# A two-layer graph network: ten closing chunks of plain float32 are rounded and split like the others

**Trace summary.** How to read it: one execution, slowest core, us unless ns; L and a number is a source line. 1 busy time by engine, 2 the same in 40 slices (tenths; PEclk the granted TensorE clock), 3 DMA queues, 4 the chain that set the end, 5 groups by cost and what they waited for, 6 DMA issues and landing times.

```text
span 1449.4 us, 16816 instructions
## 1 busy us (share of the span) xinstructions
PE 1439.4 (99%) x6450; PEld 1187.0 (82%) x6450; DVE 1052.4 (73%) x1032; ACT 871.3 (60%) x916; POOL 0.2 (0%) x4
## 2 busy tenths in 40 slices
PE   9999999999999999999999999999999999999998
PEld 7888888888888888888888888888888888888776
DVE  6888877777777777767676667667667567667886
ACT  5777766666655555556555555545545455556785
POOL 0000000000000000000000000000000000000000
PEclk9999999999999999999999999999999999999999
DMA  9999999889888888888888888888887788988994
GB/s 371 355 387 343 344 350 319 306 319 328 300 287 304 292 302 289 284 283 286 280 280 277 267 278 278 262 268 278 259 269 264 254 257 280 327 304 310 339 353 167
DMA packets 122335, 431.23 MB, mean 298 GB/s; under 512 B 13840, under 2 KB 14224, under 8 KB 122256
## 3 DMA queue, kind: packets, MB, share of 16 engines
q1 hardware_dynamic: 122112, 430.10, 86.5%
q10 hardware_dynamic: 144, 0.07, 0.0%
HBM read 425.92 MB, written 4.19 MB: 297 GB/s over the span
## 4 chain that ended last, share of the span: by engine, by line
PE 99%; DVE 0%; DMA 0%; ACT 0%; issue 0%; ACTq 0%
PE one L563 16%; PE one L565 16%; PE one L567 16%; PE again L563 9%; PE again L567 9%; PE again L565 9%; PE two L565 7%; PE two L563 7%; PE two L567 7%; PE again L559 1%; PE small L585 1%; PE small L574 1%; PE one L594 0%; DMA w_sb<-w 0%; PE one L559 0%; DVE a_lo L416 0%
## 5 line engine op out<-in xcount | busy, mean ns | idle before, releaser
L416 DVE TENSOR_TENSOR a_lo<-a_raw,a_hi 128x1024 fp32r<-128x1024 f32 x775 | 941.9, 1223 | 355.1 <-ACT a_hi L326 312.9
L326 ACT CAST a_hi<-a_raw 128x1024 fp32r<-128x1024 f32 x775 | 810.6, 1050 | 524.6 <-PE two L567 371.7
L563 PE MATMUL one<-a_hi,y_lo 128*128 128x512 f32 x1012 | 396.3, 392 | 1.3 <-DVE a_lo L416 1.3
L565 PE MATMUL one<-a_hi,y_hi 128*128 128x512 f32 x1012 | 393.8, 389 | 0.0
L567 PE MATMUL one<-a_lo,y_hi 128*128 128x512 f32 x1012 | 393.8, 389 | 0.0
L563 PEld LDWEIGHTS one<-a_hi,y_lo 128*128 128x128 f32 x1012 | 190.0, 188 | 40.5 <-issue 2.1
L567 PEld LDWEIGHTS one<-a_lo,y_hi 128*128 128x128 f32 x1012 | 189.9, 188 | 39.5
L565 PEld LDWEIGHTS one<-a_hi,y_hi 128*128 128x128 f32 x1012 | 190.1, 188 | 38.4
L563 PE MATMUL again<-a_hi,z_lo 128*128 128x512 f32 x538 | 214.9, 399 | 0.1
L567 PE MATMUL again<-a_lo,z_hi 128*128 128x512 f32 x538 | 209.6, 390 | 0.0
L565 PE MATMUL again<-a_hi,z_hi 128*128 128x512 f32 x538 | 209.4, 389 | 0.0
(11 more groups left out here) (66 smaller groups left out, 307.8 us busy)
## 6 DMA issues: line engine op xcount, KB each, us to landing
a_raw<-a_t SPq DMA_DIRECT2D x787, 512.0 KB, 5.1
side<-x_t SPq DMA_DIRECT2D x16, 256.0 KB, 8.2
x_again<-x_t SPq DMA_DIRECT2D x16, 256.0 KB, 4.3
out<-side SPq DMA_DIRECT2D x16, 256.0 KB, 5.5
z_lo_place<-a_t SPq DMA_DIRECT2D x6, 512.0 KB, 7.1
y_hi_place<-a_t SPq DMA_DIRECT2D x3, 512.0 KB, 6.4
w_sb<-w ACTq DMA_DIRECT2D x1, 64.0 KB, 3.6
w_sb<-w SPq DMA_DIRECT2D x1, 64.0 KB, 4.8
```

The lines of the kernel that those rows point to most:

```text
L326: nc.scalar.copy(hi(n), raw(n)).then_inc(a_hi_made, 1)
L416: nc.vector.tensor_tensor(lo(n), raw(n), hi(n), ALU.subtract).then_inc(a_lo_made, 1)
L563: nc.tensor.matmul(total(s), lo_of[:, c.kb, k], hi(n)[:, t, :], start=begins, stop=False, skip_group_check=goes_on)
L565: nc.tensor.matmul(total(s), hi_of[:, c.kb, k], hi(n)[:, t, :], start=False, stop=False, skip_group_check=goes_on)
```

**Old kernel.**

| what | value |
|---|---|
| time, median of 3 (lowest to highest) | 1451.41 us (1451.12 to 1451.65) |
| profiled execution: its own time | 1451.21 us |
| profiled execution: span | 1449.4 us |
| PE (TensorE matmul) busy | 1439.4 us, 99% |
| DVE (VectorE) busy | 1052.4 us, 73% |
| ACT (ScalarE) busy | 871.3 us, 60% |
| stretch 1400 to 1425 us, in the closing stage: PE / DVE / ACT busy of 25 us | 25.00 / 22.17 / 20.80 us |
| the same stretch: granted TensorE clock, DMA rate | 1.00, 358 GB/s |

**Computes.**

```python
h = relu(A @ (x @ W1) + b1)
h = relu(A @ (h @ W2) + b2)
y = x + h
out = (y - mean(y)) / sqrt(var(y) + 1e-5)      # over the 128 columns
```

**Change tried.** The first closing chunk of the ten rows is no longer marked as native, so it goes through the rounding on ScalarE, the subtraction on VectorE and the three float32r products per tile. `z_raw`, the plain float32 copy of part of z, and its semaphore go; a tile of zeros for the first filler products takes the place of its other use. The row's chunks now all take a buffer of `a_hi`. The native chunk that opens the first layer stays.

```diff
             self.chunks.append(Chunk(CLOSE, r, blocks - GROUP + i // CHUNKS, i % CHUNKS, [("close", r)], home,
-                                     i == 0 and home is None))
+                                     False))
...
-        z_raw = sb("z_raw", [P, HALF * P])
+        zeros = sb("zeros", [P, P])
...
             def round_z(r):
                 act.wait_ge(z_summed, r + 1)
-                if r == blocks - GROUP:
-                    nc.scalar.copy(z_raw[:, :], small[:, 0, :HALF * P]).then_inc(z_raw_made, 1)
                 nc.scalar.copy(z_hi[:, r, :], small[:, 0, :]).then_inc(z_hi_made, 1)
...
-            nc.vector.memset(z_raw[:, :P], 0.0).then_inc(zeros_set, 1)
+            nc.vector.memset(zeros[:, :], 0.0).then_inc(zeros_set, 1)
...
                         if c.native:
-                            weights = h1 if c.kind == LAYER1 else z_raw
-                            last = nc.tensor.matmul(total(s), weights[:, k], raw(n)[:, t, :],
+                            last = nc.tensor.matmul(total(s), h1[:, k], raw(n)[:, t, :],
                                                     start=begins, stop=ends, skip_group_check=goes_on)
...
             for _ in range(FILLERS):
-                nc.tensor.matmul(two[:, :P], z_raw[:, :P], z_raw[:, :P], start=True, stop=True)
+                nc.tensor.matmul(two[:, :P], zeros[:, :], zeros[:, :], start=True, stop=True)
...
-            pe.wait_ge(z_raw_made, 1)
             for w, i in plan.order:
```

More of the change, by code:

```diff
@@ L209, in gnn_kernel @@
         y_summed, y_hi_made, y_lo_made = sem("y_summed"), sem("y_hi_made"), sem("y_lo_made")
-        h1_made, z_raw_made, y_raw_made = sem("h1_made"), sem("z_raw_made"), sem("y_raw_made")
+        h1_made, y_raw_made = sem("h1_made"), sem("y_raw_made")
         zeros_set, y_half_summed = sem("zeros_set"), sem("y_half_summed")
```

**Effect.** The edit hardly moved the run time (+0.27%).

The changed kernel took 1455.40 us (median of 11, 1454.37 to 1456.11) against 1451.47 us of the kernel before: a ratio of 1.0027, 95% interval 1.0019 to 1.0034, so slower by 2.8 to 4.9 us. The profiled execution is the shortest of the eleven: 1454.37 us, span 1452.5 us, 3.1 us more than the span of before.

The account below looks back on a forecast made before the run. VectorE was to become the closing stage's limit: 9 x 6.67 + 3 x 5.54 = 76.65 us against some 73.5, a 4.3 us slip less 1.87 us lead, so about 2.4 us later: 1453.8 us, range 1451.4 to 1456.0.

Parts of the forecast that it names:

- VectorE takes 6.67 us for a row with four subtractions, and becomes the limit: Closing stage: four subtractions make VectorE's row 6.67 us, up from 5.54 with three and above TensorE's new 5.93.
- VectorE's last remainder slips 4.3 us: End of closing stage: with the first added subtraction counted, VectorE's last remainder of a split chunk comes 4.3 us later.
- The end slips by that less 1.87 us, the lead of the last remainder over its product: Kernel's end: the 4.3 us slip less the 1.87 us from remainder ready to its use, about 2.4 us later.
- TensorE's part is worth 3.6 us if it stays the limit: Closing stage: split products take TensorE from 6.29 to 5.93 us a row, 0.36 us each, 3.6 over ten rows.
- ScalarE, with 6.1 to 6.4 us a row, should just keep ahead: Closing stage: with one more rounding a row, ScalarE has some 6.1 to 6.4 us of work and just keeps ahead.
- The way to the other side: Closing stage: VectorE's waits and lead absorb the subtractions, TensorE stays limit, 3.6 us less, 1447.8 us; faster by over 0.2%: 0.10.

**Why the prediction was right, and its size too small.**

The main cause: the added subtractions make VectorE the slowest engine of the closing stage, the last 100 us or so, in which the kernel finishes one row of blocks after another. Ten more subtractions on VectorE alone, in the kernel before and with its plain float32 chunks kept, took 1455.28 us; the changed kernel took 1455.40 and the kernel before 1451.47. The forecast was 1453.8 us, with 0.50 for a time within 0.2% of before and 0.40 for one slower by more: the direction was right, but the measured 0.27% lies beyond the case that it held likeliest.

- "VectorE takes 6.67 us for a row with four subtractions, and becomes the limit": right. The trace of the changed kernel shows 6.68 us for such a row and 5.55 us for a row with three, with VectorE busy 24.45 of 25 us where it was 22.17 before. For the twelve rows from the first statistics to those two rows before the last plain row the forecast was 76.65 us, and 76.96 us was measured. The Trainium skill, in "VectorE: DVE Perf Modes", section "The TRN2 errata", gives (N+151)/0.96 ns for a float32 tensor-tensor add of N elements per partition; for 1024 that makes an estimate of 1224 ns. The trace of the changed kernel agrees, with a mean of 1224 ns for one subtraction. Queued without a wait, a subtraction let the next operation start 1.13 us after its own start, and it is this figure that the sum needed.
- "VectorE's last remainder slips 4.3 us": right. The last remainder of the last row that is split in the closing stage moved from 1431.35 to 1435.48 us, by 4.13 us; the profiled execution of the changed kernel had reached the closing stage 0.41 us earlier (first residual at 1351.23 against 1351.64 us), so counted from there the slip is 4.54 us.
- "The end slips by that less 1.87 us, the lead of the last remainder over its product" (a lead is the time from a tile being ready to its use): this is the step that failed. The lead that ran out first was another one. Each row's transposes stand on TensorE after two chunks of the next row, and need the residual that VectorE writes just before its last subtraction; that lead was 1.18 us before and 0.05 us after, and 1.12 us of it was used (the residual slipped 4.13 us and the transposes 3.01). The last remainder was still ready 0.80 us ahead of its product. Counted from the first residual, 4.54 less 1.12 is 3.4 us, and from there to the end the span grew by 3.5 us (97.8 to 101.3); the forecast had 2.4. With the ten subtractions added alone the two leads came down to 0.13 and 0.82 us in the same way. This is read from three traces; no run changes the one lead by itself.
- The rest of the measured 3.9 us is open. In the kernel with the ten subtractions alone, whose profiled execution took 1455.18 us, the stretch from the first residual to the end was 101.3 us as well (1352.11 to 1453.4), so what lies beyond the 3.5 us in that execution comes ahead of the closing stage, where the edit does nothing.
- "TensorE's part is worth 3.6 us if it stays the limit": right in size. With the new subtractions and roundings both left out, the kernel took 1447.77 us against 1451.42, 3.65 us less, at 5.92 us a row.
- "ScalarE, with 6.1 to 6.4 us a row, should just keep ahead": true at VectorE's pace of 6.67 us a row. The price was an estimate and too high: where ScalarE waited for no other engine, a row with four roundings took it 5.93 us. At TensorE's pace, also 5.93, that leaves it nothing in hand. With the subtractions alone left out the kernel took 1450.61 us, no measurable gain over 1451.31: ScalarE was busy 23.77 of 25 us, VectorE waited for its roundings, and ScalarE itself waited 1.9 us in 50 for TensorE to free a buffer of rounded chunks. So a faster subtraction alone would not have brought the whole gain; whether the roundings' time or the four buffers stood in the way is not told apart.
- The way to the other side, slack and leads absorbing the subtraction, is what the trace shows when fewer rows are split. With rows 3, 7, 11 and 14 alone split TensorE was busy all of the 25 us from 1400 to 1425, and the kernel took 1450.64 us against 1451.31, within its interval no slower than 0.6 us; the loss of 1.6 us that a fixed price for each split chunk would give did not appear. Whether the gain of 0.36 us a row came is not resolved.

The Trainium skill, in "Perfetto Trace Analysis", section "Identifying the Most-Contended Engine", takes occupancy as a fair measure for VectorE and ScalarE of how close they are to their limit, but not matmul busy time for TensorE. The traces here agree on the first: VectorE, at 24.45 of 25 us, was the engine that others waited for. On the second they say less: TensorE was busy 24.72 of 25 us in the kernel with the ten extra subtractions, which was set by VectorE's pace.

**What to carry to other kernels.**

When work is moved off the limiting engine, add up a row of each engine that receives some, with every operation at its queued spacing, and compare it with the limiting engine's new time, not its old one: here 6.67 us on VectorE against 5.93 on TensorE was the forecast. What the late engine cost at the end came out here, in the traces, as its slip less the shortest of its leads (1.18 us, not 1.87); look at every place where the limiting engine reads something from it, not only at the tile that the change adds.

**What the runs showed that was not expected.**

Moving a row's transposes to a later place on TensorE, to spare it the wait for the residual, made the changed kernel slower by about 1 us (1456.42 against 1455.40 us). TensorE then waited for the remainders instead, and the later transposes delayed the statistics that VectorE takes from them, by 1.4 us over three rows; the second is the likely cause, but no run shows it alone. And the gain came back only when two engines were relieved: 1450.61 us without the subtractions, 1447.77 us without the roundings and their buffers as well.
